# Three node phases begun inside the last 77 edge tiles of the passes before them

## The edit

The row-loaded tiles become 48 and move to the front of the pass (tiles 0 to 47); 1,613 tiles are gathered, so the last one gathered is also the last in order of destination. Of these the last 77 (from LATE = 1,536) are taken in 14 slots written out one by one: a slot does its 4 or 8 tiles, then one turn of the node phase for nodes that no later tile reaches. The matmuls of the phase read `agg` itself, without the copy, and ScalarE clears it behind them instead of GpSimd; the intermediate tiles move from the arena, which the pass uses, to `h_nm`. TensorE waits for VectorE's adds once in 4 tiles. GpSimd passes no barrier behind a pass: it waits only until the new table is stored. The output of TensorE's second phase for the self term goes to `big`.

```diff
 NT = -(-E // (P * U)) * U
 NIT = NT // U
 FULL = 100
-QUADS = FULL // 4
+QUADS = FULL // 4 - 1
 ROW_TILES = 2 * QUADS
 TAIL = -(-E // P) - FULL * U - ROW_TILES
-ROW_AT = FULL * U + TAIL
+ROW_AT = 0
+GATHERS = FULL * U + TAIL
+LATE = QUADS * 4 * U
 QROWS = P // 2
 assert 0 < TAIL < U
 CHUNKS = -(-N // P)
@@ -45,6 +47,18 @@
 NF = C7 * D
 assert C7 * NLOOP == CHUNKS
 
+
+def tiles_before(k, ahead=0):
+
+    return min(-(-(NC * (k + 1) + E - N) // P) - ahead, -(-E // P) - ahead)
+
+
+def slot_at(k):
+
+    return min(GATHERS, LATE + -(-(k * (GATHERS - LATE)) // (NLOOP - 1) // 4) * 4)
+
+
+assert all(slot_at(k) >= tiles_before(k, ROW_TILES) for k in range(NLOOP))
 F32 = mybir.dt.float32
 BF16 = mybir.dt.bfloat16
 I32 = mybir.dt.int32
+        def arrive(eng, who):
 
             phases[who] += 1
             eng.drain().then_inc(phase, 1)
+
+        def barrier(eng, who):
+
+            arrive(eng, who)
             eng.wait_ge(phase, 5 * phases[who])
...
+                self.first = ROW_TILES if k > 2 else 0
...
+
+        def late_slot(t, rows):
+
+            return bank(6 + t // 4 % 2, P, t % 4 * P, rows)
+
+        def late_slots(who, stages, eng, body, tiles, more):
+
+            for stage in stages:
+                stage.start(eng, who)
+            at = LATE
+            for k in range(NLOOP + more):
+                if k < NLOOP:
+                    tiles(at, slot_at(k))
+                    at = slot_at(k)
+                body(k)
+
+        def turn_of(k, late):
+
+            return k - late if 0 <= k - late < NLOOP else None
...
-            sp.dma_start(idxw[:, half * HALF:(half + 1) * HALF], src_idx[:, bass.ds(i * U + half * HALF, HALF)]
+            sp.dma_start(idxw[:, half * HALF:(half + 1) * HALF], src_idx[:, bass.ds(i * U + ps.first + half * HALF, HALF)]
...
-                dve.tensor_scalar(out=S[:, j % U, :], in0=w("iota") if ps is PL2 else iota_ps, scalar1=column[:, bass.ds(i * U + j, 1)],
+                dve.tensor_scalar(out=S[:, j % U, :], in0=numbers, scalar1=column[:, bass.ds(i * U + ps.first + j, 1)],
...
-        E0 = Stage("e0", act="aggc", pool="zero", on=dict(act=D0, pool=D0))
-        E1 = Stage("e1", pe="M", dve="mean sum", on=dict(pe=D1, dve=D1))
+        E1 = Stage("e1", pe="M", dve="mean sum", act="zero", on=dict(pe=D1, dve=D1, act=D0))
         E2 = Stage("e2", pe="ZT", act="z", sp="stored", on=dict(pe=DT, act=DY))
         E3 = Stage("e3", pe="SELF", act="zT", dve="self", on=dict(pe=CT, act=CT, dve=CU))
-        F0 = Stage("f0", act="aggc", pool="zero", on=dict(act=E0, pool=E0))
-        F1 = Stage("f1", pe="M", dve="mean sum", on=dict(pe=E1, dve=E1))
+        F1 = Stage("f1", pe="M", dve="mean sum", act="zero", on=dict(pe=E1, dve=E1, act=E1))
         F2 = Stage("f2", pe="ZT", act="z", on=dict(pe=E2, act=E2))
         F3 = Stage("f3", pe="BOTH", act="zT", on=dict(pe=E3, act=E3))
         F4 = Stage("f4", act="tab", dve="self", sp="stored", on=dict(dve=E3))
-        GX = Stage("gx", pe="T", act="aggc", dve="mean sum x")
...
-        aggc, z_f, zr_f, zT3, kept = uT, r1, zT, hT, zT[:, 0:NF]
-        zs_f = tb2_f
+        aggc, kept = uT, zT[:, 0:NF]
+        z_f, zs_f, zr_f, zT3 = (h_nm[:, k * NC:(k + 1) * NC] for k in range(4))
+        late_tb, late_v_f = n3(h_nm[:, 4 * NC:4 * NC + NF]), h_nm[:, 0:NF]
...
+            def late_idx(ps, then=None):
+
+                def tiles(frm, to):
+                    for t in range(frm, to):
+                        if t % HALF == HALF - 1 and t < FULL * U:
+                            next_idx_summed(sp, ps, t // U, t % U // HALF)
+                    if to == GATHERS and then:
+                        sp.wait_ge(ps.summed, GATHERS + U)
+                        first_idx(then)
+
+                return tiles
+
...
             pool_gathers_rows(pool, PL3a)
-            barrier(pool, "pool")
-            zero_loop(E0, "act.aggc")
+            arrive(pool, "pool")
+            pool.wait_ge(s_tab[E2], 16 * NLOOP)
             pool_gathers_rows(pool, PL3b)
-            barrier(pool, "pool")
-            zero_loop(F0, "act.aggc")
+            arrive(pool, "pool")
+            pool.wait_ge(s_tab[F4], 16 * NLOOP)
             pool_gathers_rows(pool, PL3c)
...
+            def cleared(stage, n):
+                copy(stage, n, "zero", agg[:, n * NC:(n + 1) * NC], w("zero").to_broadcast([P, NC]), "pe.M")
+
...
+            def slot_e(k):
+                if (n := turn_of(k, 3)) is not None:
+                    E2.after(act, n, "pe.ZT")
+                    copy(E3, n, "zT", zT3, bank(2, NC), "pe.SELF<")
+                if (n := turn_of(k, 2)) is not None:
+                    E1.after(act, n, "dve.sum")
+                    copy(E2, n, "z", zr_f, zs_f, "pe.ZT<", "sp.stored<", func=ACT.Relu)
+                if (n := turn_of(k, 1)) is not None:
+                    cleared(E1, n)
+
+            late_slots("act", (E1, E2, E3), act, slot_e, no_tiles, 3)
...
-                regular(FULL, range(TAIL))
-                row_add(QUADS - 1, 1, FULL * U + TAIL)
-                barrier(dve, "dve")
+                row_add(QUADS - 1, 1, LATE)
+
+            def late_adds(ps):
+
+                def tiles(frm, to):
+                    for t in range(frm, to):
+                        if t == frm or t % U == 0:
+                            n = min(U - t % U, to - t)
+                            b, t0 = dve_bases(slice(ps.first + t, ps.first + t + n)), t
+                        dve.wait_ge(ps.summed, min(t // 4 * 4 + 4, GATHERS) + U)
+                        dve.wait_ge(ps.added, t + 4)
+                        win = agg[0:ps.rows, bass.ds(b[t - t0], P)]
+                        dve.tensor_tensor(out=win, in0=late_slot(t, ps.rows), in1=win, op=ALU.add).then_inc(ps.added, 1)
+                        if t + HALF < GATHERS:
+                            dve_s(dve, ps, t // U, rel, [t % U + HALF], w("iota"))
+
+                return tiles
...
+            def late_sums(ps, then=None):
+
+                def tiles(frm, to):
+                    for t in range(frm, to):
+                        tile_landed(pe, ps, t // U, t % U)
+                        pe.wait_ge(ps.s_ready, t + 1)
+                        if t % 4 == 0:
+                            pe.wait_ge(ps.added, t + 4 if t == LATE else t)
+                        mm(late_slot(t, ps.rows), ps.msg[:, t % U, :], S[:, t % U, :]).then_inc(ps.summed, 1)
+                    if to == GATHERS and frm < to and then:
+                        pe.wait_ge(ps.summed, GATHERS + U)
+                        pe.sem_inc(then.summed, U)
+
+                return tiles
+
+            def all_added(ps, n):
+
+                pe.wait_ge(ps.added, tiles_before(n, ROW_TILES) + 4)
+                if n == 0:
+                    for h in range(2):
+                        pe.wait_ge(rows_added[h], ps.turns + QUADS + 1)
+                        pe.wait_ge(rows_ready[h], ps.turns_s + QUADS + 1)
+                    pe.wait_ge(ps.s_ready, LATE + HALF)
+                hold(pe)
+
+            def product(dst_bank, lhsT, weight):
+                for c in range(C7):
+                    last = mm(bank(dst_bank, H, c * H), lhsT[:, chunk(c)], w(weight))
+                return last
+
+            def slot_e(k):
+                if (n := turn_of(k, 0)) is not None:
+                    all_added(PL3a, n)
+                    E1.after(pe, n, "dve.mean<")
+                    E1.done(product(0, agg[0:D, n * NC:(n + 1) * NC], "wn0"), "pe", "M")
+                if (n := turn_of(k, 3)) is not None:
+                    E3.after(pe, n, "act.zT", "dve.self<")
+                    E3.done(product(4, zT3, "ws1"), "pe", "SELF")
+                if (n := turn_of(k, 2)) is not None:
+                    E2.after(pe, n, "act.z")
+                    E3.after(pe, n, "act.zT<")
+                    E2.done(transposes(2, lambda c: zr[:, c, :], P, H), "pe", "ZT")
+
+            def slot_f(k):
+                if (n := turn_of(k, 0)) is not None:
+                    all_added(PL3b, n)
+                    F1.after(pe, n, "dve.mean<")
+                    F1.done(product(0, agg[:, n * NC:(n + 1) * NC], "wn1"), "pe", "M")
+                if (n := turn_of(k, 3)) is not None:
+                    F3.after(pe, n, "act.zT")
+                    F4.after(pe, n, "act.tab<", "dve.self<")
+                    F3.done(product(4, zT3, "wns2"), "pe", "BOTH")
+                if (n := turn_of(k, 2)) is not None:
+                    F2.after(pe, n, "act.z")
+                    F3.after(pe, n, "act.zT<")
+                    F2.done(transposes(2, lambda c: zr[:, c, :], P, H), "pe", "ZT")
+
+            def slot_g(k):
+                if (n := turn_of(k, 0)) is not None:
+                    all_added(PL3c, n)
+                    GX.after(pe, n, "dve.mean<")
+                    hold(pe)
+                    for c in range(C7):
+                        last = pe.transpose(bank(0, D, c * D), agg[0:D, n * NC + c * P:n * NC + (c + 1) * P],
```

(169 more changed lines are left out.)

2 lines of the change are left out of this document (removed).

## What the kernel has to compute

```python
def _mean_agg(h, src, dst, deg):
    summed = jax.ops.segment_sum(h[src], dst, num_segments=N_NODES)
    return summed / deg[:, None]

def _sage_layer(h, src, dst, deg, w_self, w_neigh, b):
    h_neigh = _mean_agg(h, src, dst, deg)
    return jax.nn.relu(h @ w_self + h_neigh @ w_neigh + b)
...
h = _sage_layer(feat, src, dst, deg, ws0, wn0, b0)
h = _sage_layer(h, src, dst, deg, ws1, wn1, b1)
h = _sage_layer(h, src, dst, deg, ws2, wn2, b2)
```

## The kernel as it stood

| what | value |
|---|---|
| time, median of 3 | 13081.59 us (13079.46 to 13083.41) |
| profiled execution | 13104.88 us, span 13103.0 us |
| busy shares over the span | POOL 73%, PE 67%, DVE 50%, ACT 10% |
| first node phase (table 128 wide), between the gathers | about 8,861 to 8,940 us |
| second node phase | about 10,952 to 11,042 us |
| third node phase, to the end | 13,061 to 13,103 us |
| DVE work for one edge tile | S 336 ns, add 286 ns |
| DVE work for a turn of the first phase | scaling 1,092, self sum 1,352, bias 1,091 ns |
| ACT, each copy of 128x896 | 950 ns |

### Its profile

One profiled execution on the slowest core, in us unless ns is written; L12 is line 12 of the kernel. 1 busy time (PEld: TensorE's weight loads), 2 busy tenths in 40 slices (PEclk: granted clock), 3 DMA queues, 4 the chain that ended last, 5 costly groups with the idle time before them and its releaser, 6 DMA issues. The chain is left out here.

```text
span 13103.0 us, 269056 instructions
## 1 busy us (share of the span) xinstructions
PE 8769.1 (67%) x35955; PEld 5883.3 (45%) x35955; DVE 6491.5 (50%) x21931; ACT 1263.8 (10%) x2378; POOL 9514.5 (73%) x10031
## 2 busy tenths in 40 slices
PE   6888888777777777777765555556666666555555
PEld 5666666555555545455442222224444444222222
DVE  4444443555555666666664444444444444444444
ACT  1000001333333300000010000001000001000000
POOL 5777775677777677777757777776777775777776
PEclk5555555555555555555555555555555556555555
DMA  4333332444444211111111111111222221111111
GB/s 100 86 86 85 85 86 68 99 105 104 105 104 105 63 39 39 40 39 40 39 32 29 29 29 29 29 29 61 56 56 56 56 56 43 29 29 29 29 29 35
DMA packets 951766, 750.21 MB, mean 57 GB/s; under 512 B 651072, under 2 KB 666530, under 8 KB 950323
## 3 DMA queue, kind: packets, MB, share of 16 engines
q0 software_dynamic: 314400, 375.36, 12.6%
q1 hardware_dynamic: 616668, 361.62, 10.1%
q10 hardware_dynamic: 19512, 3.36, 0.1%
HBM read 649.93 MB, written 84.39 MB: 56 GB/s over the span
## 5 line engine op out<-in xcount | busy, mean ns | idle before, releaser
L1307 PE MATMUL PS<-arena 128*64 128x128 f32 (+2 forms) x23278 | 6125.2, 434 | 3823.6 <-DVE agg L305 1907.5
L1307 PEld LDWEIGHTS PS<-arena 128*64 128x64 f32 (+2 forms) x23278 | 3664.7, 224 | 6062.7 <-issue 3119.0
L254 POOL DMA_INDIRECT arena<-table,idxw x4992 | 4751.4, 952 | 1631.3 <-issue 1431.1
L233 POOL DMA_INDIRECT arena<-table,idxw x4833 | 4571.4, 946 | 1523.6 <-issue 1362.8
L305 DVE TENSOR_TENSOR agg<-PS,agg 64x128 f32 (+2 forms) x9825 | 2804.5, 285 | 4974.2 <-PE PS L1307 4554.3
L296 DVE TENSOR_SCALAR arena<-PS,rel 128x128 f32<-128x128 f32 x8177 | 2660.1, 338 | 10.4 <-issue 9.6
L1307 PE MATMUL PS<-W,arena 17*128 17x64 f32 (+5 forms) x5092 | 997.6, 388 | 51.6 <-ACT arena L736 17.4
L1307 PEld LDWEIGHTS PS<-W,arena 17*128 17x128 f32 (+3 forms) x5092 | 941.4, 294 | 155.9 <-issue 124.0
L1225 DVE TENSOR_TENSOR_SCAN arena<-arena,PS 64x512 f32<-64x512 bf16 x416 | 529.0, 1272 | 586.9 <-PE PS L1488 583.4
L1307 PE MATMUL PS<-big 128*128 128x64 f32 x3328 | 767.0, 412 | 14.2 <-DMA big<-dst_term 11.5
L1307 PEld LDWEIGHTS PS<-big 128*128 128x128 f32 x3328 | 739.3, 327 | 64.1 <-issue 55.0
(11 more groups left out here) (114 smaller groups left out, 1744.4 us busy)
## 6 DMA issues: line engine op xcount, KB each, us to landing
arena<-table,idxw POOLq DMA_INDIRECT x9825, 2.4
arena<-table SPq DMA_DIRECT2D x6400, 0.2 KB
arena<-table ACTq DMA_DIRECT2D x6400, 0.2 KB
arena<-ea_in SPq DMA_DIRECT2D x208, 256.0 KB, 3.0
edge_term<-arena SPq DMA_DIRECT2D x208, 256.0 KB
big<-relative SPq DMA_DIRECT2D x208, 256.0 KB
big<-dst_term SPq DMA_DIRECT2D x1664, 32.0 KB
arena<-edge_term SPq DMA_DIRECT2D x208, 256.0 KB
```

What stands on the lines that cost most here:

```text
L233: pool.indirect_dma_start(out=ps.msg[:, j, :], out_offset=None, in_=table[ps.k], in_offset=bass.IndirectOffsetOnAxis(ap=idxw[:, j:j + 1], ...
L254: pool.indirect_dma_start(out=ps.msg[:, j, :], out_offset=None, in_=table[ps.k], in_offset=bass.IndirectOffsetOnAxis(ap=idxw[:, j:j + 1], ...
L1307: return pe.matmul(out_, lhsT, rhs, start=start, stop=stop)
```

## Measured

Run time stayed within half a per cent, down by 0.25%.

The changed kernel takes 13048.79 us (median of 11 runs, 13047.52 to 13051.28) against 13082.83 us for the kernel before in the same runs: ratio 0.9975, 95% interval 0.9965 to 0.9984. That is 34 us faster, inside the predicted range, where 87 us were forecast.

A forecast was written before the change was run, and what follows sets the result against it. Gathers were taken to bound the last three passes, TensorE the first two node phases, and three about equally loaded engines their overlap. Savings of 30 + 35 + 30 less 8 gave 87 us: 12,995 us, range 12,935 to 13,060.

The forecast's parts named there:

- TensorE bounds the phases and the gathers bound the passes; the change lays one over the other.: Last three passes: gathers pace at 1.26 us each; node phases, about 80, 90 and 42 us, move over 77 gathers.
- The first mixed stretch takes some 145 us, the second 152, because three engines need 97 us each and the clock is high half the time.: First two node phases laid over gathers: 145 us against 177, 152 against 187; 30 and about 35 us saved.
- The clock will be high or low by how dense the matmuls are, and saturation at half clock speaks against its staying low.: TensorE in mixed stretches: dense matmuls lift its clock from 0.50 to 1.00; at half clock it would be nearly saturated.
- The third phase hides, but for a tail of about 12 us: 30 us saved.: Third node phase: little TensorE work, hidden under gathers except a tail of about 12 us; 30 us saved.
- Two more gathers per pass cost 8 us.: Last three passes: two more tiles each gathered instead of loaded by rows, 1.26 us apiece; 8 us lost.
- The strongest way to slower, a clock at 0.50 throughout,: First two mixed stretches at clock 0.50 last about 208 and 217 us, kernel about 13,120 us; slower had chance 0.07.

## Looking back

### Why the gain was forecast too large

The main cause: the change does overlap the phases with the gathers, and that is worth about 100 us, but it also issues TensorE's first product of a turn (M, sums times weights) one step earlier, while VectorE's scaling of that product stays where it was. The product of turn k needs the bank, the place in PSUM, that the scaling of turn k-1 empties, and that scaling now stands in VectorE's order behind the bias sum and the adds of the whole slot. TensorE stands idle for it 47 us in the first mixed stretch (8,752 to 8,919 us, in which the last tiles and the first phase share the engines) and 58 us in the second, and much of the work behind these pauses runs at the low clock. This gave back 82 us (measured without the overlap) to 97 us (with it). With M put back into the step of its scaling, and nothing else changed, the kernel took 12947.6 us, 126 us under the kernel before on that chip; with the scaling moved ahead of the adds instead, 12954.3 us, 120 under.

Point by point:

- *TensorE bounds the phases and the gathers bound the passes; the change lays one over the other.* Right. With the order mended, the overlap alone is worth 13062.7 - 12947.6 = 115 us, against the 95 us that were forecast for the three phases: by the periods 48, 44 and 22 us, where 30, 35 and 30 were forecast.
- *The first mixed stretch takes some 145 us, the second 152, because three engines need 97 us each and the clock is high half the time.* This step failed. They took 167 and 177 us. The guess on the clock was right (0.74 granted in the first stretch, between the levels 0.5 and 1.0), and TensorE's busy time of 116 us was even under the estimate, as was VectorE's (80 us for 97). What was missing is idle time: 51 us of the 167 and 70 us of the 177 in which TensorE does nothing. The 145 us are TensorE's work alone, halfway between 97 us at the high and 193 us at the low clock; that the engines wait for each other was said, but no term stood for it, and no turn was followed through both engines in the order in which each was given its instructions. The diff showed it: in step k TensorE now does M of turn k, where it did that of turn k-1, the scaling of turn k-1 stayed in step k, and VectorE's adds were put in front of it. Measured from the first gather of a pass to that of the next, the first two periods gained 7.5 and 2.7 us instead of 30 and 35 less the gathers.
- *The clock will be high or low by how dense the matmuls are, and saturation at half clock speaks against its staying low.* Half right: it did not stay at 0.50, but it fell anew in the slots, behind TensorE's pauses. With eight idle products in each pause M's matmuls took 291 ns instead of 375, the granted clock of the first stretch was 0.91 instead of 0.74, and the kernel took 13005.2 us, some 38 us less than without them (0.9946 against 0.9975 of the time of before), so about that much of the loss hangs on the clock. The Trainium skill ("TensorE: Matmul & The Clock Gate", "HAM oscillation") tells of a kernel that waits in each tile and then restarts cold each time. The trace agrees in part: from 8,805 us on, the two products behind pauses of 4.2 to 4.7 us took 3.24 to 3.35 us each per seven matmuls, where 1.82 to 1.83 us is seen at the high clock, but behind pauses of 2.9 to 3.2 us the first still took 1.82 to 1.83 us and only the second 3.16 to 3.34.
- *The third phase hides, but for a tail of about 12 us: 30 us saved.* The tail is right: 12.3 us from the last gather to the end. The period gained 34.5 us, but by another sum: the overlap is 22 us of it (without it the period takes 2048.1 us, with it 2026.3), and the rest comes because the changed phase is shorter by itself. Without overlap it ends 35.2 us after the last gather, where the kernel before took 46.6 us; which part of the change does this was not tried. TensorE's wait for the scaling there, 35.6 us, falls into time in which gathers run anyway (POOL's idle time is only the usual 0.3 us of issue).
- *Two more gathers per pass cost 8 us.* Not seen by itself: with neither overlap nor the new order the changed kernel takes 0.9991 of the time of before (interval 0.9981 to 1.0000), 11 us less, so what the change drops (the copies of the sums, barriers of GpSimd) presumably pays for them; which of it does was not tried.
- *The strongest way to slower, a clock at 0.50 throughout,* did not come. But the new form without its overlap is 70 us slower than before, by the order alone: with M put back it is 11 us faster than before.

The Trainium skill ("TensorE: Matmul & The Clock Gate", Architectural detail) states that VectorE's queue is strictly first in, first out. The trace agrees: in the slot that begins at 8805.15 the input of the scaling had been ready since M of the turn before ended, at 8801.20, and the scaling started only behind the last add, at 8810.28. The Trainium skill's "Perfetto Trace Analysis" (Optimization Strategy) says that a gap which repeats can mean that buffers are short. Here the same gap came 13 times in the first stretch, 47.0 us in all, with the same buffers that, in another order, show 3.6 us of it.

What stays open: in the second stretch of either mended kernel TensorE still waits 24 to 27 us for the bias sum, which waits for a copy of ScalarE; whether that can go too was not tried. Nor was a second place in PSUM for M: the code gives banks 0 and 1 to M, 2 and 3 to the transposes, 4 and 5 to the second product and 6 and 7 to the tiles.

### What to carry to other kernels

When two stages are merged so that engines share a stretch, adding up the busy time of each engine gives only a floor; write down the order of instructions of each engine for one turn, and follow the ring of waits through it, above all where a single buffer is handed back. In this kernel the consumer that frees the buffer belonged ahead of the bulk work in its engine's order, or the producer one step later: either edit was worth about 90 us. An ablation that takes the intended gain away, while it keeps the rest, shows at once whether the rest costs something.

### What the hardware showed that was not expected

The clock of TensorE fell and rose within single slots of about 12 us. After a pause of 4.3 us in which it did nothing, the next 14 matmul instructions took 3.35 us (granted clock 0.50) and the 14 behind them as long; the 8 instructions of the four tiles that followed took 1.09 us (granted clock 1.00), where the pass, at 0.50, needs 0.66 us for two. After a pause of 3.1 us in the next slot the first 14 took 1.82 us, still at 1.00, and the 14 behind them 3.33 us, at 0.51: the fall came after the work had begun again. 28 us of products that nobody reads, put into the pauses of a stretch, made the period 24 us shorter.
